# Feature matching with a split fp32 product: the subtraction moves from VectorE to GpSimd, the add of halves from GpSimd to VectorE

**Trace summary.** One profiled execution on the slowest core, in us unless ns is written; L12 is line 12 of the kernel. 1 busy time (PEld: TensorE's weight loads), 2 busy tenths in 40 slices (PEclk: granted clock), 3 DMA queues, 4 the chain that ended last, 5 costly groups with the idle time before them and its releaser, 6 DMA issues.

```text
span 2836.2 us, 59450 instructions
## 1 busy us (share of the span) xinstructions
PE 2714.9 (96%) x15768; PEld 2220.9 (78%) x15768; DVE 2508.9 (88%) x5411; ACT 2149.7 (76%) x4906; POOL 1832.6 (65%) x1026
## 2 busy tenths in 40 slices
PE   3999999999999999999999999999999999999966
PEld 2888888888888888888888888888888888888843
DVE  3899998999889898998989999898989988998968
ACT  4777777777777777777777777777777777777756
POOL 5666666767666676666667666666766667676740
PEclk9999999999999999999999999999999999999988
DMA  6666666666666666665766666676666667666640
GB/s 228 181 189 184 176 178 182 183 195 190 193 167 200 185 176 179 190 195 173 202 188 179 182 177 184 171 210 192 185 185 178 177 179 187 194 193 190 167 137 7
DMA packets 244104, 510.88 MB, mean 180 GB/s; under 512 B 42717, under 2 KB 177407, under 8 KB 243693
## 3 DMA queue, kind: packets, MB, share of 16 engines
q1 hardware_dynamic: 243693, 506.34, 63.6%
HBM read 502.39 MB, written 2.46 MB: 178 GB/s over the span
## 4 chain that ended last, share of the span: by engine, by line
PE 89%; DVE 4%; issue 3%; DMA 1%; ACT 1%; SPq 1%; POOL 0%; DVEq 0%; ACTq 0%; POOLq 0%
PE banks L655 84%; PE banks L639 4%; DVE te_both L511 2%; ACT hi_all L350 1%; DVE raw_all L606 1%; DMA labd<-lab_down 0%; DVE junk L533 0%; DMA raw_all<-L_conv_train_labels 0%; DMA raw_all<-x 0%; DVE raw_all L616 0%; SPq L266 0%; POOL tsc_all L449 0%; ACT sq_all L403 0%; PE banks L676 0%; PE banks L677 0%
## 5 line engine op out<-in xcount | busy, mean ns | idle before, releaser
L655 PE MATMUL banks<-hi_all,te_hi 128*121 128x484 f32 x3840 | 1475.3, 384 | 45.6 <-POOL te_lo L459 25.2
L362 ACT ACTIVATE banks<-banks 121x484 f32<-121x484 f32 x1920 | 1077.2, 561 | 560.8 <-PE banks L655 557.4
L655 PE MATMUL banks<-lo_all,te_hi 128*121 128x484 f32 x3840 | 1464.3, 381 | 0.0
L533 DVE CUSTOM_DVE_ANT_0 junk<-banks,labb 121x484 bf16<-121x484 f32 x1920 | 1233.5, 655 | 183.3 <-ACT banks L362 140.7
L443 POOL TENSOR_TENSOR sumsq<-sq_all 128x484 f32<-128x484 f32 x496 | 630.9, 1272 | 879.7 <-ACT sq_all L343 834.9
L655 PE MATMUL banks<-hi_all,te_lo 128*121 128x484 f32 x3840 | 1154.4, 382 | 0.0
L449 POOL TENSOR_TENSOR tsc_all<-raw_all,rkb 128x968 f32<-128x968 f32 x483 | 1143.2, 2367 | 11.2 <-DMA rkb<-rkd 11.2
L505 DVE TENSOR_TENSOR lo_all<-tsc_all,hi_all 128x968 fp32r<-128x968 f32 x482 | 890.2, 1847 | 71.7 <-ACT hi_all L350 66.6
L655 PEld LDWEIGHTS banks<-hi_all,te_hi 128*121 128x121 f32 x3840 | 699.8, 182 | 211.9 <-issue 46.0
L655 PEld LDWEIGHTS banks<-hi_all,te_lo 128*121 128x121 f32 x3840 | 700.1, 182 | 140.8
L655 PEld LDWEIGHTS banks<-lo_all,te_hi 128*121 128x121 f32 x3840 | 700.2, 182 | 139.0
(11 more groups left out here) (50 smaller groups left out, 541.8 us busy)
## 6 DMA issues: line engine op xcount, KB each, us to landing
raw_all<-L_conv_train_feats SPq DMA_DIRECT2D x500, 484.0 KB, 7.2
rkb<-rkd SPq DMA_DIRECT2D x484, 242.0 KB, 7.3
labb<-labd SPq DMA_DIRECT2D x482, 228.8 KB
te_both<-L_conv_test_feat SPq DMA_DIRECT2D x17, 484.0 KB, 8.5
te_both<-L_conv_train_labels SPq DMA_DIRECT2D x32, 226.9 KB, 11.6
te_rkb<-rkd SPq DMA_DIRECT2D x17, 242.0 KB, 7.8
rkd<-rk_rows SPq DMA_DIRECT2D x256, 2.8 KB
rkd<-rk_rows SPq DMA_DIRECT2D x68, 3.3 KB
```

The costliest lines, as they stand in the source:

```text
L362: act.activation(bank, bank, ACT.Exp, accum_out=column(den, par, s, t)).then_inc(exped, 1)
L533: dve.tensor_tensor_reduce(out=junk[t][:, :], in0=s_bank[(s * JT + t) % BANKS], in1=labb[s % LAB][:, :], scale=1.0, scalar=0.0, op0=ALU.mu ...
L655: mm = pe.matmul(s_bank[(s * JT + t) % BANKS], te_part(te, par, c, t), part[s % PART][:, c, :], start=(k == 0), stop=(k == 5))
```

**Starting point.**

- median of three runs: 2838.4 us (2836.46 to 2839.14)
- profiled execution, its span: 2838.38 us, 2836.2 us
- TensorE matmul busy: 2714.9 us (96%)
- VectorE busy: 2508.9 us (88%)
- ScalarE busy: 2149.7 us (76%)
- GpSimd busy: 1832.6 us (65%)
- GpSimd add of halves L443, 128x484: x496, mean 1272 ns
- GpSimd product L449, 128x968: x483, mean 2367 ns
- VectorE subtraction L505, 128x968: x482, mean 1847 ns
- VectorE weighing L533, 121x484: x1920, mean 655 ns
- scores matmuls in the chain that ended last: from 53.1 us, last near 2736 us

**Task.**

```python
tr = tr / jnp.sqrt(jnp.einsum('bij,bij->bj', tr, tr))[:, None, :]
te = te / jnp.sqrt(jnp.einsum('bij,bij->bj', te, te))[:, None, :]
sim = jnp.einsum('bij,bik->bjk', te, tr)
sim = sim.reshape(nseq, p2, nmem, p2).transpose(2, 0, 1, 3)
labels_down = _bilinear(train_labels, (wf, hf)).reshape(nmem, nseq, p2)
p = jax.nn.softmax(softmax_temp * sim, axis=3)
pmt_down = jnp.einsum('mnij,mnj->mni', p, labels_down).reshape(nmem, nseq, wf, hf)
pmt = _bilinear(pmt_down, (wl, hl))
mean = jnp.mean(pmt, axis=0, keepdims=True)
std = jnp.std(pmt, axis=0, ddof=1, keepdims=True)
certainty = jnp.exp(ALPHA / (1.0 + std ** 2) - ALPHA)
return certainty * mean + test_scores
```

**Patch.** GpSimd's `add` becomes VectorE's, VectorE's `take_rest` becomes GpSimd's. The sizes of both stay. In the loop VectorE adds after the second tile of a slot, where it had subtracted after the third; GpSimd subtracts right after its product. Ahead of the loop VectorE does ten adds before the labels and the first inverse roots, and the other six after the scaling of the test features; GpSimd does three products, the test features' subtraction and then two subtractions for pairs.

```diff
@@ gpsimd
-            def add(q, s, bodies=0):
-
-                pool.wait_ge(squared, q + 1)
-                if s >= SUM:
-                    pool.wait_ge(normed, bodies + ((s - SUM) // U + 1))
-                pool.tensor_tensor(sumsq[:, s % SUM, :], sq[s % 2][:, 0, :], sq[s % 2][:, 1, :], ALU.add).then_inc(added, 1)
+            def take_rest(q, s):
+                pool.wait_ge(rounded, q + 1)
+                pool.tensor_tensor(lo[s % PART], tsc[s % TSC], hi[s % PART].bitcast(F32), ALU.subtract).then_inc(rest, 1)
...
             add_test(0)
-            for q in range(SQUARE):
-                add(q, q)
             for q in range(SCALE):
                 scale(q, q, 1)
             rest_test(0, 0)
+            for q in range(ROUND):
+                take_rest(q, q)
 
             with pool.Fori(0, NSEQ // 2) as n2:
                 for s, par, i, u in slots():
                     q, n = n2 * TWO + s, n2 * 2 + par
-                    add(q + SQUARE, s + SQUARE, n2 * (TWO // U))
                     scale(q + SCALE, s + SCALE, n2 * (TWO // RK) + ((s + SCALE) // RK + 1))
+                    take_rest(q + ROUND, s + ROUND)
...
@@ vector
-            def take_rest(q, s):
-                dve.wait_ge(rounded, q + 1)
-                dve.tensor_tensor(lo[s % PART], tsc[s % TSC], hi[s % PART].bitcast(F32), ALU.subtract).then_inc(rest, 1)
+            def add(q, s, bodies=0):
+
+                dve.wait_ge(squared, q + 1)
+                if s >= SUM:
+                    dve.wait_ge(normed, bodies + ((s - SUM) // U + 1))
+                dve.tensor_tensor(sumsq[:, s % SUM, :], sq[s % 2][:, 0, :], sq[s % 2][:, 1, :], ALU.add).then_inc(added, 1)
...
+            for q in range(SUM):
+                add(q, q)
             add_labels(lab_first, 0)
             for step in range(RSQ):
                 inverse_root(0, step)
             scale_test(0)
-            for q in range(ROUND):
-                take_rest(q, q)
+            for q in range(SUM, SQUARE):
+                add(q, q)
...
                             weigh(q, s, par, t)
-                            if t == 2:
-                                take_rest(q + ROUND, s + ROUND)
+                            if t == 1:
+                                add(q + SQUARE, s + SQUARE, n2 * (TWO // U))
```

**Forecast.** The prediction took TensorE's scores matmuls, busy for 96% of the span, to bound the kernel. It summed 2838.4 + 6 for the later start + 3 for the test subtractions = 2847 us, range 2828 to 2885.

**After the run.** Run time went up by 1.3%.

The changed kernel takes 2873.3 us (2871.09 to 2886.84, 4 runs) against 2838.8 us, a ratio of 1.013 with a 95% interval of 1.0101 to 1.0165. It is slower, as forecast, by 34.5 us where 9 had been put. The range of 2828 to 2885 us holds it.

What follows compares the result with a forecast made beforehand.

Steps and rivals of the forecast that it cites:

- a longer start: Ahead of the loop: adds after the test features' scaling delay squares and rounding, so the scores start 6 us later.
- TensorE waiting on the test features' subtraction: In the loop, once a sequence: GpSimd's extra subtraction makes TensorE wait 0 to 1 us, 16 times; 3 us in the sum.
- a case in which GpSimd sets the pace: In the loop: GpSimd's subtraction really costs 3.2 us, its 5.7 us or more a pair set the pace; about 2890 us.
- GpSimd keeps up: In the loop: product, subtraction, time behind VectorE's add and test features need 5.4 of 5.59 us a pair; just fits.
- The 47 us that TensorE waits for VectorE's weighing stay, by and large: In the loop: VectorE's held-up add costs nearly as much as its 1,847 ns subtraction, so TensorE's 47 us of waits remain.
- the way to the other side: Test features' scaling: VectorE without long subtractions stops holding up TensorE, half of 47 us goes; 2823 us; faster given 0.17.

**Why the forecast of slower was right, and its size was not.**

**The main cause.** The exchange makes GpSimd busy 83% of the span instead of 65% and gives VectorE, for every pair, an add that reads two operands in SBUF. Such an add stands still while GpSimd works: 0.65 us of own work, 1.68 us on average, up to 2.77. Every one of the 432 adds held up in the loop ended 0.52 to 0.53 us after the GpSimd instruction that it met. A small step of the inverse root stands too (0.21 us alone, 1.31 on average, 0.72 before the change). The weighing that frees the score banks queues behind them, and the waits of TensorE's weight loads for it rose from 27 to 67 us. With the add written as a reduction over one operand, 1.20 us in every case and so more work, the kernel took 2824.3 us instead of 2873.3. With the stop that VectorE makes at each return of the loop shortened as well, it took 2815.2 us, against 2873.7 for the same kernel with the two-operand add. The form of this one instruction is worth 49 to 58 us, more than the whole loss of 34.5.

The Trainium skill ("SBUF — State Buffer", section "Who interferes with whom") says that a VectorE instruction with two SBUF inputs contends with a GpSimd instruction that reads SBUF, and that `tensor_reduce` never contends on this chip. By that rule the add had to wait out GpSimd and the reduction not. The traces agree: 651 to 2772 ns for the add, 1165 to 1219 ns for the reduction.

**How much of "slower" was foreseen.** The forecast of 9 us more was made of 6 for a longer start and 3 for TensorE waiting on the test features' subtraction, with nothing for the rest of the loop. Of the 34.5 us, only the start's 3.8 came by the way described. The loop's 26 are the difference of two terms that had been left at nothing, 49 us lost and 23 won. So the direction was right in good part by luck. The range held the result by luck as well: it reached up to 2885 for a case in which GpSimd sets the pace, and that case did not come.

**GpSimd keeps up: right.** Its new subtraction was put at 2.3 us, from reading the 3.2 us of the existing test subtraction as 2.2 us of work and a wait. It has a median of 2.287 us, and the test subtraction took 2.27 where nothing held it up. Product and subtraction, put at 5.2 us a pair with the time behind VectorE's add, measured 4.85. GpSimd still idles 278 us for ScalarE's rounding, and TensorE waits for its result once, 5.8 us. The slow case of 2890 us did not come.

**The start: right in kind, 6 us forecast, 3.8 measured.** The chain was as described: squares wait for the adds that VectorE now does after scaling the test features, and behind them the rounding of the test features moves from 44.57 to 51.26 us. In return the product and the test subtraction run undisturbed (the latter 2.27 us, 3.14 before), and the first products begin at 39.57 us instead of 40.87.

**Test subtraction, 3 us by way of GpSimd: mis-sized, and by another way.** With this subtraction cut to 8 columns in the loop the changed kernel took 2862.2 us, 11 less. TensorE doesn't wait for GpSimd's result; VectorE waits behind a GpSimd without pauses.

**"The 47 us that TensorE waits for VectorE's weighing stay, by and large": the step that failed.** The figure itself was misread: 27.1 us of the weight loads and 20.2 us of the matmuls are the same 17 stops, seen on two rows of the profile, so there were about 27 us and not 47. And they didn't stay. The forecast compared averages: an add that is held up costs VectorE about what the subtraction cost. That came true, 1.68 us against 1.85, and VectorE's busy time is the same to 12 us. But by the 30 slots of a sequence (a slot is one pair's turn in the loop) the old subtraction took about 1.9 us in most and 3.2 in its worst, while the new add takes 1.3 us in calm slots and 2.0 to 2.5 us where GpSimd is behind, and there the root step stands too. In slots 18 to 24 this costs TensorE nothing. Around VectorE's other extra work, the finishing of a sequence, the labels and the return of the loop, it does, 3.1 us a sequence (49 us in all). That no slack is left there is my explanation; that the add's form makes nearly all of these waits go is shown.

The relief that had been named as the way to the other side came in full: the 1.45 us that every sequence had lost after the scaling of the test features vanished (23 us in all). It had been put at half of 47, which is nearly all of the true wait. The loop's 26 us are the difference. Another 3.4 us come after the last scores: the last weighing ends 4.6 us after them instead of 3.0, and the rest was not traced.

**The rival: a stop of VectorE at the loop's return.** At each of the seven returns VectorE stands still before its first weighing, about 1.3 us in the kernel before and 5.4 us in the changed one. Sixteen idle memsets ahead of the loop took that down to 2.3 us, and the kernel stayed at 2873.7. Twenty of them in the kernel before raised it to 3.5 us, and that kernel stayed at 2837.1. So the stop alone is not what made the change slower, though 16 of the loop's lost microseconds stand right behind it: without it the same time was lost a few slots later. Only with the waits behind GpSimd gone does it show: 2824.3 us with it, 2815.2 without. The Trainium skill ("Runtime: NRT & Kernel Launch", section "Instruction fetch mechanics") says that a taken branch whose target isn't in the current window of instructions forces a fetch before execution can go on. That the stop depends on what stands ahead of the loop fits this; no run here shows the fetch itself.

**What stays open.** Why the stop at the return is as long as 7.6 to 9.5 us in the kernel without any add in its loop was not tried. Nor was the rest of the changed kernel's waits taken apart by instruction: the reduction frees VectorE and GpSimd at once, and which of the two brings how much is not told apart. In the loop of the changed kernel GpSimd also waited 63 us, 49 times, for inverse lengths that came late (4 us, 3 times, before); no wait of TensorE in the loop is put down to GpSimd, but what these pauses did to VectorE is not known.

**What to carry to other kernels.**

Before work moves between VectorE and GpSimd, look at how many operands VectorE's instruction reads from SBUF, and count it with GpSimd's instruction on top in the slots where GpSimd has no pause, not on average. The number of operands is not the whole test: the root step (`tensor_scalar`, int32) reads one operand from SBUF and had a median of 2.28 us in the changed kernel, 0.21 with the reduction in the add's place. Two halves of one tile can be added as a reduction over one operand: longer alone (1.20 us against 0.66), but not held up in any of 496 instances. An engine with an unchanged total can still lose time, so compare the two traces slot by slot against the engine that sets the pace. And TensorE's waits stand in the profile twice, for weight loads and for matmuls: take one row, not the sum.

**What the runs showed of the hardware that I had not expected.**

The wait goes both ways, in turns: VectorE's add runs when GpSimd's instruction ends, and GpSimd's next one then takes 2.7 us instead of 2.29 (in the kernel before, with the longer subtraction on VectorE, 3.2 to 3.3). No add waited for two GpSimd instructions in a row: the longest took 2.77 us, less than one of theirs and its own work.

Sixteen instructions that do nothing, ahead of a loop, changed VectorE's stop at each return from 5.4 to 2.3 us, and twenty of them in the kernel before did the opposite, 1.3 to 3.5 us. The view of waits puts such a stop down to ScalarE, which had long been done: at the first return by 6.7 us (tile made at 396.9 us, weighing at 403.62).
